# Drains of GpSimd's DMA queue inside the last quarter, and weight copies of the first quarter at other places

**Trace summary.** The page is one execution under the profiler, slowest core; times in us unless marked ns, Lnnn a source line. Parts: engine busy times, 40 slices in busy tenths (PEclk is TensorE's granted clock), DMA queues, the critical chain, the costliest instruction groups (busy, mean ns, idle before and its releaser), DMA issues.

```text
span 419.9 us, 8483 instructions
## 1 busy us (share of the span) xinstructions
PE 387.9 (92%) x2828; PEld 279.0 (66%) x2828; DVE 264.7 (63%) x664; ACT 226.9 (54%) x360; POOL 120.1 (29%) x164
## 2 busy tenths in 40 slices
PE   5969789999999899887999999999999999999991
PEld 2745444466565455756977878879788897978870
DVE  4696966777876653873666656566565666656661
ACT  3225547656565466305857656556565564655640
POOL 4082092011010260428887500000000000143432
PEclk9869859999999899969999999999999999999996
DMA  6685494081011465307887505910049000011211
GB/s 219 141 217 111 84 207 171 6 176 69 13 51 54 174 277 170 132 13 227 302 256 235 174 27 189 413 40 12 27 171 420 38 21 25 12 65 47 75 50 38
DMA packets 26165, 54.05 MB, mean 129 GB/s; under 512 B 6726, under 2 KB 16778, under 8 KB 25994
## 3 DMA queue, kind: packets, MB, share of 16 engines
q1 hardware_dynamic: 20954, 41.48, 30.8%
q0 software_dynamic: 3664, 11.19, 8.2%
q10 hardware_dynamic: 1516, 0.99, 1.0%
HBM read 39.20 MB, written 7.01 MB: 110 GB/s over the span
## 4 chain that ended last, share of the span: by engine, by line
PE 77%; DVE 8%; ACT 4%; issue 3%; DMA 2%; ACTq 1%; POOL 1%; SPq 1%; DVEq 0%; POOLq 0%
PE bank L1208 26%; PE bank L1253 12%; PE bank L1232 5%; PE bank L992 4%; PE bank L931 3%; PE bank L1073 3%; PE bank L1260 3%; PE bank L894 3%; PE bank L970 3%; PE bank L982 3%; DVE row_max L1603 2%; PE bank L1048 2%; PE bank L1100 1%; DMA delta_sb<-in_delta_dram 1%; PE bank L870 1%
## 5 line engine op out<-in xcount | busy, mean ns | idle before, releaser
L1208 PEld LDWEIGHTS bank<-slot_io,w_now 128*128 128x128 f32 x1024 | 122.4, 192 | 8.2 <-issue 5.5
L1208 PE MATMUL bank<-slot_io,w_now 128*128 128x128 f32 x1024 | 126.2, 276 | 1.3 <-ACT w_now L1440 0.8
L1872 DVE TENSOR_TENSOR hidden<-bank,b_sb 128x512 f32<-128x512 f32 x64 | 44.2, 691 | 56.3 <-PE bank L1208 56.1
L1440 ACT ACTIVATE w_now<-w_sb 128x1024 f32 x66 | 68.9, 1046 | 10.5 <-issue 10.2
L1453 ACT ACTIVATE gate<-hidden 128x256 f32<-128x256 f32 x76 | 31.6, 415 | 72.4 <-DVE hidden L1872 59.8
L1253 PE MATMUL bank<-w_sb,act_ut 128*128 x256 | 66.9, 384 | 0.0
L1603 DVE TENSOR_REDUCE row_max<-bank 128x3 f32<-128x462 f32 (+1 forms) x96 | 52.9, 579 | 15.4 <-PE bank L931 15.2
L1360 ACT ACTIVATE probs<-bank 128x512 f32<-128x512 f32 x80 | 45.6, 597 | 24.4 <-PE bank L970 14.5
L1253 PEld LDWEIGHTS bank<-w_sb,act_ut 128*128 128x128 f32 x256 | 43.7, 191 | 11.6 <-issue 8.3
L821 POOL DMA_INDIRECT b_lane<-q_parts,lane_row x12 | 11.5, 959 | 111.4 <-DVE hidden L1876 110.2
L699 POOL TENSOR_SCALAR var<-mv 128x1 f32<-128x1 f32 (+2 forms) x18 | 4.2, 233 | 125.2 <-DVE mv L1640 89.6
(11 more groups left out here) (188 smaller groups left out, 534.5 us busy)
## 6 DMA issues: line engine op xcount, KB each, us to landing
w_sb<-in_weights_dram SPq DMA_DIRECT2D x32, 768.0 KB, 6.6
q_stack<-q_split SPq DMA_DIRECT2D x18, 256.0 KB, 5.0
rows<-row_buf SPq DMA_DIRECT2D x17, 256.0 KB, 2.1
x_sb<-in_x_dram SPq DMA_DIRECT2D x4, 512.0 KB, 5.3
b_sb<-in_b_dram SPq DMA_DIRECT2D x1, 1024.0 KB, 7.2
k_stack<-k_split SPq DMA_DIRECT2D x12, 77.0 KB
q_stack<-q_split ACTq DMA_DIRECT2D x6, 128.0 KB, 3.2
q_stack<-q_split SPq DMA_DIRECT2D x6, 128.0 KB, 3.9
```

The lines of the kernel that those rows point to most:

```text
L1208: ins = pe.matmul(h_ps[ring(j)][:, P * m:P * (m + 1)], w1_now[:, ring(j), k, P * m:P * (m + 1)], slot_io[:, tile, P * k:P * (k + 1)], star ...
L1440: act.activation(w1_now[:, ring(j), :, :].rearrange("p k n -> p (k n)"), w_sb[:, bass.ds(buffer + experts[number], 1), 0:KD * 2 * HQ].rear ...
L1872: dve.tensor_tensor(hidden[:, ring(j), :, :], h_ps[ring(j)][:, :].rearrange("p (m n) -> p m n", n=P), b1_now.to_broadcast([P, HIDDEN_BLOCK ...
```

**Timings so far.**

- median of 3 runs: 420.94 us (418.73 to 421.57)
- profiled execution, its time: 421.68 us
- profiled execution, its span: 419.9 us
- PE busy: 387.9 us, 92% of the span
- DVE busy: 264.7 us, 63%
- ACT busy: 226.9 us, 54%
- GpSimd busy: 120.1 us, 29%

**Task.**

```python
x = x + attention(layernorm(x), ctx, tau, delta, Wq, ..., bo)
n = layernorm(x)
top1 = argmax(softmax(n @ router_w + router_b))
for i in range(8):
    h = n @ w1[i] + b1[i]
    a, g = split(h, 2)
    y = (a * sigmoid(g)) @ w2[i] + b2[i]
    out += where(top1 == i, y, 0)
x = x + out
```

**Patch.** It has two parts.

The first is in GpSimd's program for the last quarter. A `drain()` stands now ahead of the loop over the 19 output writes, and one behind the write of items 8 and 14 (`RETIRED_AT`). [...] The drain at the close of the block is there before and after.

The second is in the first quarter:

- ACT copies the up weights of tile one (`load_expert(1)`, `move_w1(1, ...)`) right behind those of tile zero, ahead of `copy_in(0)` and `copy_in(1)`. It was behind them.
- ACT's two copies of pieces for each mixed tile stand behind `copy_in` and `gates` of the same item. They were ahead of both. The number of items that they are ahead stays at three and two.
- DVE's copy of a piece is done three items ahead, no longer two.

No instruction is removed. No DMA is added or moved. Three drains are added.

```diff
--- before.py
+++ after.py
@@ -110,6 +110,8 @@
 BUSY_BEFORE_REST, BUSY_BEFORE_ROOMS, BUSY_BEFORE_PIECES, BUSY_BEFORE_FFN = 8, 3, 6, 9
 GATHERED_AHEAD = 6
 FIRST_COLLECTED = TILES - 2 * TPC
+
+RETIRED_AT = (8, 14)
 
 RING = 3
 
@@ -852,6 +854,7 @@
                 for task in range(MIXED_TILES):
                     load_b1(q, task)
             load_b1(QUARTERS - 1, 0)
+            pool.drain()
             for j in range(ITEMS):
                 tile = tile_of(LATER_ITEMS[j])
                 if LATER_ITEMS[j][0] == "mixed" and LATER_ITEMS[j][1] < MIXED_TILES - 1:
@@ -859,6 +862,8 @@
                 pool.wait_ge(y_added, ITEMS * (QUARTERS - 1) + j + 1)
                 pool.indirect_dma_start(out, bass.IndirectOffsetOnAxis(slot_row[:, 1, tile:tile + 1], 0),
                                         slot_io[:, tile, DIM:2 * DIM], None).then_inc(s_out, 16)
+                if j in RETIRED_AT:
+                    pool.drain()
             pool.wait_ge(s_out, 16 * SLOT_TILES)
 
         @block.tensor
@@ -1463,10 +1468,10 @@
             load_expert(0)
             act.wait_ge(quarter_ready, 1)
             move_w1(0, 0, 0, 0)
+            load_expert(1)
+            move_w1(1, 1, 1, 0)
             copy_in(0)
             copy_in(1)
-            load_expert(1)
-            move_w1(1, 1, 1, 0)
             act.wait_ge(mixed_routed, 1)
             for j in range(ITEMS):
                 if j + 2 < ITEMS:
@@ -1478,13 +1483,13 @@
                     if j + 2 == ITEMS:
                         act.wait_ge(quarter_ready, 2)
                     move_w1(j + 2, j + 2 - ITEMS, LATER_ITEMS[j + 2 - ITEMS][1], EXPERTS)
+                for n in range(tiles_upto(j + 1), tiles_upto(j + 2)):
+                    copy_in(n)
+                gates(j, j)
                 for ahead, at in ((3, 2), (2, 3)):
                     for task in piece_due(0, j, ahead):
                         load_expert(piece_number(task, at))
                         move_piece(0, task, at, 0)
-                for n in range(tiles_upto(j + 1), tiles_upto(j + 2)):
-                    copy_in(n)
-                gates(j, j)
 
             with act.Fori(1, QUARTERS, 1) as q:
                 buffer = act.snap((q % 2) * EXPERTS)
@@ -1922,7 +1927,7 @@
                 if j >= 1:
                     copy_u(0, j - 1, FIRST_ITEMS)
                 gated(j, j, FIRST_ITEMS)
-                for task in piece_due(0, j, 2):
+                for task in piece_due(0, j, 3):
                     load_expert(piece_number(task, 1))
                     if task == 0:
                         dve.wait_ge(quarter_ready, 1)
```

**After the run.** The edit saved 1.3% of the run time.

The changed kernel takes 414.56 us, the median of 4 runs (414.11 to 415.14). The kernel before took 420.0 us over the 4 runs timed beside it. The ratio is 0.987, with a 95% interval of 0.985 to 0.990. The prediction was 414.9 us, in a range of 413.1 to 417.1. The profiled execution took 414.11 us, with a span of 412.3.

The account below looks back on a forecast made before the run. PE was taken as the bound, without a gap, from the second quarter to the last matmul. Closing drain 4.24 plus first quarter 1.8 gave 6.04 us, so 420.94 - 6.04 = 414.9 us, range 413.1 to 417.1.

Parts of the forecast that it names:

- The closing drain: GpSimd's drain at the program's end: 0.49 us in place of 4.73, 4.24 us gained, all on the path.
- The step that might have failed: From GpSimd's opening and closing drains: a drain with n DMAs since the last one costs 0.17 + 0.08 n us.
- The drain ahead of the loop: Before the last quarter's writes: 36 DMAs, 3.05 us, costing nothing because GpSimd idles there for 13.55 us.
- The two inside: Drains behind items 8 and 14: next write at most 0.7 and 0.5 us late, last three writes keep their places.
- The first quarter: ACT's and DVE's reordered copies there: 1.8 us gained, with bounds 0.3 and 1.9.
- the terms of 0.8 and 1.1 us: First quarter: PE's wait for tile one's up weights (0.8) and its waits for DVE's piece at mixed tiles (1.1) go.
- The step against it: First quarter: DVE's copy at item 3 delays item 4's bias, gates and ACT's second piece; 0.1 us lost, at most 1.5.
- DVE's copies: First quarter: the three copies take 0.96 to 1.58 us for one shape; the short one has GpSimd idle beside it.
- The other engines' drains: Said to be short, 10 ns on DVE, which spoke for drains that are cheap by themselves.
- The first (nothing from the quarter): Drains work, first quarter gives little or nothing: gain 4.24 + 0 to 0.8, 415.9 to 416.7 us; chance 0.13.
- The second (fixed price): A drain's price is fixed and comes behind the landing, making last writes late at item 14: 421.8 us; chance 0.05.
- The third (the 4.73 us belongs to the close): Earlier drains cannot take over the program's closing 4.73 us, so they cost and save nothing: 419.1 us; chance 0.08.

Follow-up runs that it names:

- run 5: Changed kernel with its last drain behind the write of item 16 instead of 14; last matmul to end of span 6.53 us in place of 4.43.
- run 9: Changed kernel with ACT's piece copies back ahead of gates and the last drain behind item 15 instead of 14; ratio to the kernel before 0.988.
- run 7: Kernel before with only ACT's two piece copies moved behind copy_in and gates; first quarter 56.00 us in place of 57.23.
- run 8: Kernel before with only DVE's piece copied three items ahead; first quarter 55.89 us in place of 57.23.
- run 10: Changed kernel with ACT's piece copies back ahead of gates, drains still behind items 8 and 14; ratio to the kernel before 0.989.
- run 11: Kernel of run 9 (last drain at item 15) with the block closed without GpSimd's drain; ratio to the kernel before 0.983.
- run 12: Kernel before with tile one's weights early and DVE's piece three items ahead, no added drains, block closed without GpSimd's drain; ratio 0.990.
- run 2: Kernel before with the three moves of the first quarter and no added drain; ratio to the kernel before 0.993.
- run 3: Kernel before with 20 more 64-byte GpSimd DMAs ahead of the last quarter's writes; closing drain 6,362 ns, last matmul to end 10.43 us.
- run 4: Kernel before with only the drain ahead of the last quarter's writes, 21 DMAs left for the closing drain; it brings 2.97 of the 4.36 us.
- run 1: Kernel before with the three added drains and nothing else; ratio to the kernel before 0.991.

**Why the prediction was right.**

**The closing drain.** 4.24 us was predicted for it, and 4.35 measured. The step that might have failed, that one long record and one short one make a line, held to the end. Six closing drains are measured: 212 ns for 2 DMAs, 293 for 3, 375 for 4, 1,768 for 21, 4,729 for 57 and 6,362 for 77. They lie on 0.05 + 0.082 n us. A count that recurs in other traces has the same value to the nanosecond. I had 0.17 + 0.08 n, since I took the constant from the opening drain, which has no DMA behind it; hence 0.49 predicted and 0.375 measured. Why the opening drain, at 171 ns, lies above this line is open.

**The drain ahead of the loop** was costed at nothing, and its cover (13.55 us) was large enough. It ended at 351.9; the first write was at 361.85, on time. Its record is 4.79 us long and not about 3, since it holds the gather ahead of it (issue 347.35, landing some 3.9 us later). It ends some 0.65 us after this landing, where 36 DMAs come to 3.0 us on the line above, so most of their price was paid before. **The two inside** were costed at nothing too, and this held, but their records (2.98 and 3.09 us) are longer than the 1 to 2.5 that I gave, and the writes behind them were later than my upper end. I bounded the delay of the next write by 0.7 us (item 9) and 0.5 (item 15). It was 0.94 and 0.83. The price itself is in part paid while the write lands: the write of item 8 lands about 386.5 (2.4 us from its issue), and the drain of 10 DMAs ends at 386.97, 0.45 us later and not 0.87. What I left out stands behind the drain: the next write begins 0.73 us after the drain ends (386.97 to 387.70, 403.58 to 404.31, and 407.63 to 408.37 in run 5, which is 0.74). So the last four writes did not all keep their distances, as I had said they would: that of item 15 came late, and the three behind it stood where they were due. At item 14 the cover hid the delay. In run 9 I used the same incomplete sum for item 15, and there it cost 0.4 us.

**The first quarter.** 1.8 us was predicted, with 1.9 as the upper bound, and 2.19 measured. Here the mechanism was right and a size was off, and the bound with it: the terms of 0.8 and 1.1 us came to 1.02 and 1.23. The distances of item starts show it. Item 0 to item 3 went from 8.22 to 7.20 us (predicted 0.8, measured 1.02), item 10 to 11 from 3.89 to 2.97 (0.92 for 0.85), item 15 to 16 from 3.27 to 2.96 (0.31 for 0.24), and item 5 to 6 from 3.08 to 3.13. I read the waits view as the whole loss. It counts idle time from the drawn end of the matmul ahead (195.34 + 0.38 + 0.79 = 196.51):

```profile
195.34 0.38 PE L1202 MATMUL bank<-consts,slot_io 128*128 128x128 f32 x2
196.51 2.02 PE L1208 MATMUL bank<-slot_io,w_now 128*128 128x128 f32 x16 [0.79 <-ACT w_now L1440]
```

and in the changed kernel:

```profile
194.33 0.38 PE L1207 MATMUL bank<-consts,slot_io 128*128 128x128 f32 x2
194.55 1.95 PE L1213 MATMUL bank<-slot_io,w_now 128*128 128x128 f32 x16
```

The turning of a tile is drawn with 0.38 us, but the item behind it started 0.22 us after it (194.33 to 194.55). So where 0.79 us of idle time is listed, 0.95 us is lost (196.51 - 195.34 - 0.22). At each of the other two waits 0.07 us is missing. The sum also named ACT's move and DVE's as if both were needed for the 1.1; runs 7 and 8 show that either gives it. And the wait at item 11 is itself not fixed: in the traces with the old code the distance from item 10 to 11 is 3.74 to 3.93 us, and it grows with the time that DVE's copy happens to take there (1.43 to 1.59 us).

**The step against it** was the second ACT piece at item 6, 0.1 us. In the changed kernel ACT's second piece is the last one to be ready: it ends at 207.85 and PE starts at 208.29, 0.16 us later than at items 11 and 16 relative to the item before (3.13 against 2.97).

```profile
205.72 0.42 ACT L1458 ACTIVATE gate<-hidden 128x256 f32<-128x256 f32 x1 [0.84 <-DVE hidden L1877]
206.37 1.48 ACT L1452 ACTIVATE w_piece<-w_sb 128x1536 f32 x1 [0.23 <-issue]
```

```profile
207.17 1.03 PE L1258 MATMUL bank<-w_sb,act_ut 128*128 x4
208.29 0.61 PE L1237 MATMUL bank<-w_sb,slot_io 128*32 x1
```

With DVE's copy now at item 3, the bias of item 4 is late, the gate waits 0.84 us for it, and the piece is queued behind this gate. Where DVE's copy is early and ACT's pieces stay ahead of the gates (runs 8 to 12) the distance is 2.96 or 2.97. But the kernel before was not free of this either: its distance is 3.08, since DVE's piece ended only at 209.93, with PE at 210.27, and its first quarter's code has anything from 2.96 to 3.20 in four traces. So the 0.1 us of the prediction is of the right kind, and too small to be told from that spread.

**DVE's copies** at their new places took

```profile
L1906 DVE COPY w_piece<-w_sb x3: 960/1450/1534, 203.6 to 233.6; 128x1536 f32 x3
```

which is the spread of the earlier trace rows. The long times have GpSimd at work beside them. The third copy shows both sides. In run 2 DVE's copy takes 0.96 us, and GpSimd's add 1.52; in the changed kernel the add takes 0.73, and the copy 1.53:

```profile
233.56 0.96 DVE L1901 COPY w_piece<-w_sb 128x1536 f32 x1 [0.17 <-issue]
233.58 1.52 POOL L836 TENSOR_TENSOR slot_io<-slot_io,b_sb 128x256 f32<-128x256 f32 x1 [0.72 <-DMA slot_io<-rows,slot_row]
```

```profile
233.63 0.73 POOL L838 TENSOR_TENSOR slot_io<-slot_io,b_sb 128x256 f32<-128x256 f32 x1 [0.65 <-issue]
233.65 1.53 DVE L1906 COPY w_piece<-w_sb 128x1536 f32 x1 [0.16 <-issue]
```

Such an add takes 0.74 us in the median of the changed kernel. In these two traces the one that starts first is the short one, but at the second copy of the kernel before, the copy starts at 224.48 and takes 1.58 us, and an add that starts at 224.49 takes 0.75. So what decides which of the two is the longer one is not shown. In the kernel before the first two copies meet GpSimd's work (1.45 and 1.58 us), and the third (0.96) has GpSimd idle beside it, from 237.1 to 244.7. The three copies together take 3.99 us in the kernel before and 3.94 at the new places. So the moves add none to speak of. The lower bound of 0.3 us for the quarter's gain lay 1.5 below the 1.8, and no run shows a loss of that size: with all three moves the quarter takes 54.94 to 55.04 us in three traces.

**The other engines' drains.** I called them short on the strength of DVE's 10 ns at the opening. At the close of the kernel before they are not all short:

```profile
L204 DVEq DRAIN  x1: 464/464/464, 411.1 to 411.1; - x1
L204 PEldq DRAIN  x1: 1027/1027/1027, 410.1 to 410.1; - x1
```

Both end before the last landing (414.7) and cost nothing. So DVE's drain took 10 ns at the opening and 464 at the close, and GpSimd's 171 ns at the opening and 4,729 at the close, 82 ns for each DMA.

**The rivals.** The first (nothing from the quarter) fell with run 2: 2.29 us came from it. The second (fixed price) fell with run 3 and run 4; its other half, that the next issue comes behind the landing, held in every trace with a drain behind a write (run 5). The third (the 4.73 us belongs to the close) fell with run 1.

**The number.** That 414.9 lies within 0.4 us of the measured 414.56 is in part luck. The forecast started from a median of 420.94 us, and with one more execution of the same kernel it was 420.0. The medians fell by 5.44 us where I said 6.04, and the stretches of the traces that the change touches by 6.56. What is shown to be right is the parts, drains and quarter, and their sizes within half a microsecond.

**What to carry to other kernels.**

Look at the end of the span in the view that lists sequencer instructions: time after the last landing may be one drain of GpSimd (4.73 of 5.2 us in the kernel before), which in these traces costs 0.082 us for each DMA that this engine has issued since its last drain. One drain in a stretch where GpSimd idled (13.55 us) took 2.97 of the 4.36 us away here. A drain near the end needed room for the landing of the write ahead of it (2.4 us from its issue), for 0.3 to 0.5 us to its own end, and for 0.7 us more, until the next issue. And where a wait of the bound engine names one engine's copy, follow that engine's queue back: here the late piece of DVE was made by a wait in ACT's queue, and either queue could mend it.

**What the runs showed of the hardware that I had not expected.**

The part ahead of item 0 did not take the same time in every execution, though its code is the same. Its first 184 us by the table (busy us of PE, PEld, DVE, ACT, POOL, then PEclk, DMA), in the kernel before and in that of run 10:

```profile
0.00:184.00 184.00, 164.21 (x1036) 96.44 (x1037) 126.59 (x376) 92.01 (x175) 51.60 (x92) 0.91 0.46 130
```

```profile
0.00:184.00 184.00, 163.30 (x1104) 93.98 (x1104) 133.20 (x412) 93.45 (x177) 55.09 (x96) 0.97 0.48 133
```

With a mean granted clock of 0.91 item 0 starts at 193.24 us. With 0.97 it starts at 184.62, 8.6 us sooner, with no edit ahead of it. The other traces lie between 189.76 and 192.37. In the part from item 0 on the clock is 1.00 in all of them, and the second quarter to the last matmul takes 160.6 us in all. This is where the traces differ, and why effects of 2 us had to be read from their stretches. The times go with the clock too: of 23 executions of the kernel before, the shortest (413.42 us) has the highest mean granted clock, 0.979, and the eight longest (421.58 to 422.26) have 0.952. That the clock is the whole cause is not shown: a mean of 0.94 in the first 184 us goes with an item 0 at 192.23 in the changed kernel and at 189.76 in run 11, and 0.92 with 190.47 in run 7. What sets the mean clock of this part was not tried.
